# Moving the prefix sums of chunk states from VectorE to ScalarE and GpSimd, and reordering two turns and one result

**Profiler page.** The page is one execution under the profiler, slowest core; times in us unless marked ns, Lnnn a source line. Parts: engine busy times, 40 slices in busy tenths (PEclk is TensorE's granted clock), DMA queues, the critical chain, the costliest instruction groups (busy, mean ns, idle before and its releaser), DMA issues.

```text
span 1668.1 us, 38471 instructions
## 1 busy us (share of the span) xinstructions
PE 1607.0 (96%) x12676; PEld 1447.9 (87%) x12676; DVE 1360.9 (82%) x3105; ACT 883.0 (53%) x1618; POOL 736.9 (44%) x678
## 2 busy tenths in 40 slices
PE   6799999999999999999999999999999999999988
PEld 3689998888999888999988899988889998889877
DVE  2888888888888888888888888888888888888852
ACT  3455555555555555555565555556555555555533
POOL 1544445444444544444454444444444444444310
PEclk9899999999999999999999999999999999999999
DMA  8000000000000000000000000000000000000042
GB/s 224 4 5 13 12 10 8 13 8 13 13 11 11 8 13 8 13 13 10 12 8 9 12 13 13 10 13 8 8 13 13 13 10 8 13 8 13 10 131 80
DMA packets 45092, 34.40 MB, mean 21 GB/s; under 512 B 10320, under 2 KB 40976, under 8 KB 44880
## 3 DMA queue, kind: packets, MB, share of 16 engines
q1 hardware_dynamic: 40976, 29.94, 6.5%
q0 software_dynamic: 4096, 4.20, 1.4%
HBM read 21.24 MB, written 12.88 MB: 20 GB/s over the span
## 4 chain that ended last, share of the span: by engine, by line
PE 85%; DVE 8%; issue 3%; ACT 3%; DMA 1%; POOL 0%; ACTq 0%; DVEq 0%; POOLq 0%
PE resid L959 15%; PE ring L895 11%; PE resid L926 7%; PE ring L947 6%; PE ring L907 6%; PE ring L911 4%; PE ring L949 4%; PE ring L864 4%; PE ring L876 3%; PE ring L831 3%; PE ring L832 3%; PE ring L827 3%; PE ring L828 2%; PE ring L937 2%; DVE rot_c L1201 2%
## 5 line engine op out<-in xcount | busy, mean ns | idle before, releaser
L514 POOL TENSOR_TENSOR q_t<-rot_c,rot_s 128x512 f32<-128x512 f32 x192 | 245.1, 1277 | 273.6 <-DVE rot_s L1202 270.1
L514 POOL TENSOR_TENSOR kr<-rot_c,rot_s 128x512 f32<-128x512 f32 x192 | 243.9, 1277 | 229.3 <-DVE rot_s L1197 229.3
L959 PE MATMUL resid<-fc,hid 128*128 128x192 f32 x1536 | 271.1, 329 | 0.0
L959 PEld LDWEIGHTS resid<-fc,hid 128*128 128x128 f32 x1536 | 249.4, 190 | 8.1 <-issue 5.3
L674 ACT ACTIVATE hid<-ring,fc_b 128x512 f32<-128x512 f32 x192 | 132.1, 688 | 149.5 <-PE ring L949 146.0
L895 PE MATMUL ring<-q_t,k_t 128*128 128x128 f32 x1536 | 190.5, 277 | 0.0
L895 PEld LDWEIGHTS ring<-q_t,k_t 128*128 128x128 f32 x1536 | 179.3, 192 | 5.8 <-issue 5.5
L614 ACT ACTIVATE k_t<-ring 128x512 f32<-128x512 f32 x192 | 104.5, 598 | 146.8 <-PE ring L864 146.8
L947 PE MATMUL ring<-x_t,fc_hi 128*128 128x512 f32 x576 | 177.6, 417 | 1.4 <-DVE x_t L1292 1.4
L596 ACT ACTIVATE v<-ring 128x384 f32<-128x384 f32 x128 | 59.4, 490 | 189.0 <-PE ring L839 189.0
L1202 DVE TENSOR_TENSOR rot_s<-rot_s,sin_q 128x512 f32<-128x512 f32 x192 | 153.6, 800 | 0.0
(11 more groups left out here) (157 smaller groups left out, 3490.3 us busy)
## 6 DMA issues: line engine op xcount, KB each, us to landing
out<-res SPq DMA_DIRECT2D x32, 192.0 KB, 2.0
out<-res SPq DMA_DIRECT2D x32, 96.0 KB
out<-res SPq DMA_DIRECT2D x32, 91.5 KB
emb<-in_table,ids POOLq DMA_INDIRECT x128
sin_q<-in_sin_t SPq DMA_DIRECT2D x6, 256.0 KB, 7.1
sin_k<-in_sin_t SPq DMA_DIRECT2D x3, 512.0 KB, 6.8
sin_k<-in_ain_t SPq DMA_DIRECT2D x4, 384.0 KB, 5.1
sin_q<-in_ain_t SPq DMA_DIRECT2D x4, 384.0 KB, 6.7
```

Of the source, the lines that this page charges most:

```text
L514: nc.gpsimd.tensor_tensor(o, rot_c[:, n % 3, :], rot_s[:, n % 3, :], ALU.add).then_inc(s_rot, 1)
L959: last = mm(hb[t // 2][:, (t % 2) * D:(t % 2 + 1) * D], hid[:, m, t * P:(t + 1) * P], fc2[:, m, :], start=False, stop=m == NF - 1, skip_gr ...
```

**Starting point.**

- median of 3 runs: 1670.2 us (1668.38 to 1672.67)
- profiled execution, time: 1669.97 us
- its span: 1668.1 us
- granted TensorE clock, mean: 0.991
- TensorE matmul busy: 1607.0 us, 96%
- VectorE busy: 1360.9 us, 82%
- ScalarE busy: 883.0 us, 53%
- GpSimd busy: 736.9 us, 44%

**Task.**

```python
Q, K = xpos(x @ Wq), xpos(x @ Wk)              # 6 heads of 128, rotated
V = x @ Wv                                     # 6 heads of 64
out = ((Q @ K.T) * 128**-0.5 * decay_mask) @ V # causal, per head
g = groupnorm(out) * gn_weight + gn_bias       # moments per head over all tokens
h = h + (g * silu(x @ Wg)) @ Wo
h = h + ffn(layernorm(h))                      # gelu, 768 hidden; class rows apart
```

**Change tried.** The sums go from VectorE to two engines: ScalarE copies the three chunk products out of PSUM in one instruction, and GpSimd adds them in SBUF, two additions in place. On ScalarE the copies of pairs 1 and 2 stand between the copy of an attention output and the second swap of query halves. In TensorE's order `turn_states` of pair 0 goes behind `turn_x2`, that of pair 1 behind `hidden(b, 2)`; ScalarE's and the ring's order follow. The second `result` goes ahead of the last head moments on VectorE.

```diff
-    jobs += scores[0] + [gate(0), states[0]] + [("x2_t_ready", c, 2, BACK) for c in range(2)] + [rotary(1, 2), rotary(1, 3), outs[0], sums[1]]
-    jobs += [hidden(0), rotary(2, 0), hidden(1), gate(1)] + turned[1] + [states[1], gn(0)]
-    jobs += [hidden(2), rotary(2, 1), hidden(3), ("emb_t_ready", 0, 1, NEXT)] + scores[1]
+    jobs += scores[0] + [gate(0)] + [("x2_t_ready", c, 2, BACK) for c in range(2)] + [states[0], rotary(1, 2), rotary(1, 3), outs[0], sums[1]]
+    jobs += [hidden(0), rotary(2, 0), hidden(1), gate(1)] + turned[1] + [gn(0)]
+    jobs += [hidden(2), states[1], rotary(2, 1), hidden(3), ("emb_t_ready", 0, 1, NEXT)] + scores[1]
...
+            def state_sums(i, p):                      # GpSimd
+                pool.wait_ge(s_raw, NP * i + p + 1)
+                for c in range(1, NT - 1):
+                    if c > 1:
+                        pool.wait_ge(s_sum, 6 * i + 2 * p + c - 1)
+                    nc.gpsimd.tensor_tensor(sums[:, p % 2, c, :], sums[:, p % 2, c, :], sums[:, p % 2, c - 1, :], ALU.add)\
+                        .then_inc(s_sum, 1)
...
                 rotate(i, 1, 0)
                 rotate(i, 1, 1)
+                state_sums(i, 0)
                 if has_next:
                     pool.wait_ge(s_ln1, 4 * (i + 1))
                     gather(i + 1)
                 rotate(i, 1, 2)
                 rotate(i, 1, 3)
+                state_sums(i, 1)
                 rotate(i, 2, 0)
...
                 rotate(i, 2, 3)
+                state_sums(i, 2)
...
+            def chunk_states_evac(i, p):               # ScalarE
+                if p == 2:
+                    act.wait_ge(s_sumT, NP * i + 1)
+                elif later(i):
+                    act.wait_ge(s_sumT, NP * i - (0 if p == 0 else 1))
+                act.wait_ge(s_kv, NP * i + p + 1)
+                nc.scalar.activation(sums[:, p % 2, :, :].rearrange("p c f -> p (c f)"),
+                                     bank_of("chunk_states_ready", p)[:, 0:(NT - 1) * P], ACT.Copy).then_inc(s_raw, 1)
...
                 if has_back:
-                    x2_norm(b)
+                    x2_norm(b, (0, 1))
+                chunk_states_evac(i, 0)
+                if has_back:
+                    x2_norm(b, (2, 3))
                 gate_tanh(i, 0)
+                if has_back:
+                    x2_evac(b)
                 state_evac(i, 0)
-                if has_back:
-                    x2_evac(b)
                 swap_halves(i, 1, 0)
                 att_evac(i, 0)
+                chunk_states_evac(i, 1)
                 swap_halves(i, 1, 1)
...
                 keys_evac(i, 1)
+                if has_back:
+                    gelu(b, 2)
                 state_evac(i, 1)
-                if has_back:
-                    gelu(b, 2)
...
                 att_evac(i, 1)
+                chunk_states_evac(i, 2)
                 swap_halves(i, 2, 1)
...
                 project_gate(i, 0)                     # TensorE
+                if has_back:
+                    turn_x2(b)
                 turn_states(i, 0)
-                if has_back:
-                    turn_x2(b)
...
                 turn_keys(i, 1)
+                gn_moments(i, 0)
+                if has_back:
+                    hidden(b, 2)
                 turn_states(i, 1)
-                gn_moments(i, 0)
-                if has_back:
-                    hidden(b, 2)
...
                 rotary(i, 1, 1)                        # VectorE
-                state_sums(i, 0)
...
                 rotary(i, 1, 2)
-                state_sums(i, 1)
                 rotary(i, 1, 3)
...
                 channel_statistics(i, 1)
-                state_sums(i, 2)
                 rotary(i, 2, 3)
...
                 channel_statistics(i, 2)
+                if has_back:
+                    result(b, 1)
                 head_moments(i, 2)
-                if has_back:
-                    result(b, 1)
```

More of the change, by code:

```diff
@@ L53, in ring_jobs @@
     turned = [[("k_t_ready", 2 * p + j, 2 * NP, 0) for j in range(2)] for p in range(NP)]
-    sums = [("state_sums", 3 * p + 2, 3 * NP, 0) for p in range(NP)]
+    sums = [("chunk_states_ready", p, NP, 0) for p in range(NP)]
     states = [("state_ready", p, NP, 0) for p in range(NP)]
@@ L229, in build @@
         s_kv = sem("kv_products")
+        s_raw = sem("chunk_states_ready")
         s_sum = sem("state_sums")
@@ L263, in build @@
         by_name = {"rotary_products": s_rotm, "v_ready": s_v, "gate_ready": s_gate, "k_t_ready": s_t,
-                   "state_sums": s_sum, "state_ready": s_state, "probs_ready": s_prob, "att_ready": s_att,
+                   "chunk_states_ready": s_raw, "state_ready": s_state, "probs_ready": s_prob, "att_ready": s_att,
                    "emb_t_ready": s_embt, "ln1_steps": s_ln1, "norm_t_ready": s_normt,
@@ L651, in h2_class_rows, with x2_norm @@
                 nc.scalar.activation(h2_cls[:, :], hb[0][0:NCLS, 0:D], ACT.Copy).then_inc(s_h2c, 1)
[L653 to L658, removed]
+            def x2_norm(b, tiles=range(NT)):
+                if 0 in tiles:
+                    if later(b):
+                        act.wait_ge(s_xc, 16 * b)
+                        act.wait_ge(s_x2T, 2 * b)
+                    act.wait_ge(s_ln2, 10 * b + 10)
+                for t in tiles:
                     nc.scalar.activation(x2[:, t, :], hb[t // 2][:, (t % 2) * D:(t % 2 + 1) * D], ACT.Identity,
@@ L685, in body @@
                 if has_back:
-                    x2_norm(b)
+                    x2_norm(b, (0, 1))
+                chunk_states_evac(i, 0)
+                if has_back:
+                    x2_norm(b, (2, 3))
                 gate_tanh(i, 0)
-                state_evac(i, 0)
                 if has_back:
                     x2_evac(b)
+                state_evac(i, 0)
                 swap_halves(i, 1, 0)
                 att_evac(i, 0)
+                chunk_states_evac(i, 1)
                 swap_halves(i, 1, 1)
@@ L698, in body @@
                 keys_evac(i, 1)
-                state_evac(i, 1)
                 if has_back:
                     gelu(b, 2)
+                state_evac(i, 1)
                 if has_back:
@@ L871, in key_values @@
                     pe.wait_ge(s_v, NT * (i + 1))
-                o = take(pe, i, "state_sums", 3 * p + 2)
+                o = take(pe, i, "chunk_states_ready", p)
                 for c in range(NT - 1):
@@ L880, in turn_states @@
             def turn_states(i, p):
-                pe.wait_ge(s_sum, 9 * i + 3 * p + 3)
+                pe.wait_ge(s_sum, 6 * i + 2 * p + 2)
                 o = take(pe, i, "state_ready", p)
@@ L974, in body @@
                 project_gate(i, 0)
-                turn_states(i, 0)
                 if has_back:
                     turn_x2(b)
+                turn_states(i, 0)
                 project(i, 1, 2)
@@ L988, in body @@
                 turn_keys(i, 1)
-                turn_states(i, 1)
                 gn_moments(i, 0)
@@ L992, in body @@
                     hidden(b, 2)
+                turn_states(i, 1)
                 project(i, 2, 1)
@@ L1209, in gate_product @@
                     .then_inc(s_gate, 1)
[L1211 to L1223, removed]
             def mask(i, p):
@@ L1350, in body @@
                 channel_statistics(i, 2)
-                head_moments(i, 2)
                 if has_back:
                     result(b, 1)
+                head_moments(i, 2)
                 head_factors(i, 2)
```

**Estimate beforehand.** TensorE was taken to bound the loop; the terms gave 0.6 to 0.7 us per turn, some 20 us over 31 turns, plus perhaps a few microseconds from pair 0: 1692 us, between 1671 and 1709 us.

**Outcome.** Slower: a run takes 1.6% more time than it did.

| | before | after |
|---|---|---|
| median | 1669.42 us (4 runs, 1668.38 to 1672.67) | 1697.33 us (4 runs, 1696.75 to 1698.35) |
| ratio after / before, 95% interval | | 1.0164 (1.0147 to 1.0182) |
| span of the profiled execution | 1668.1 us | 1695.3 us |
| one turn of the loop | 48.93 us | 49.76 us |
| granted TensorE clock, mean | 0.991 | 0.990 |

The kernel became 27.9 us slower. A turn of the loop grew by 0.83 us (the first weight load of `hidden(b, 2)` stands at 812.08 and 861.84 us), and 31 turns of that are 25.7 us: the loss recurs in every turn. The clock is the same.

What follows compares the result with a forecast made beforehand.

Steps and rivals of the forecast that it cites:

- ScalarE's copy of pair 1's chunk states, ahead of the second swap of query halves, makes rotary (1, 3) 0.5 us later: On ScalarE, a 0.48 us copy ahead of the second swap delays rotary (1, 3), channel statistics and rotary (2, 0) about 0.5 us.
- `hidden(2)`, which now takes the bank that rotary (2, 0) reads, starts 0.3 us later: On TensorE, hidden(2) starts about 0.3 us later: 0.5 us less the 0.2 us the moments took in between.
- VectorE's relief brings nothing: VectorE's 0.9 us saving per pair does not advance rotary (1, 3); rival: 20.0 us wait vanishes, near 1650 us (0.18 faster).
- A few more microseconds from pair 0, whose state copy stands behind two x2 copies: On ScalarE, pair 0's state copy comes close to when outputs(0) wants it; may cost a few more microseconds.
- The turn of pair 1, 0.36 us, no longer fills the wait: On TensorE, pair 1's three transposes, 0.36 us, stood ahead of the wait and partly filled it; now they follow it.
- The earlier result brings nearly nothing: Removes 0.33 us of waiting for the second residual, but last output products still wait for gating ending at 831.72 us.

**Why the time and its main reason were right, and two terms were not.**

The prediction was 1692 us, between 1671 and 1709, slower; 1697.3 us was measured, 27.9 us more than before.

The main cause: the change delays rotary (1, 3), VectorE's rotation of the queries of pair 1's second head, by 0.81 us in the turn (9.12 us behind the first weight load of pair 0's scores, before 8.31). TensorE needs the PSUM banks that this rotary and rotary (2, 0) behind it read, so its turn grows by 0.83 us, in 31 turns 25.7 us of the 27.9. The delay has two sources that hide each other. One is ScalarE's order, in two places. The other is GpSimd's additions. With ScalarE's order mended alone (the second swap ahead of the copy of pair 1's chunk states, and pair 0's state copied between the two x2 copies) the kernel took 1690.4 us; with the additions left out alone, 1694.0 us; with both, 1667.8 us, level with the kernel before (ratio 0.9997, 0.9985 to 1.0010). Each source is enough for most of the loss.

- *ScalarE's copy of pair 1's chunk states, ahead of the second swap of query halves, makes rotary (1, 3) 0.5 us later.* Right. The start of rotary (1, 3) went from 3.72 to 4.22 us behind the first weight load of `outputs(0)`. With the additions left out, moving the copy behind the swap shortened the turn by 0.48 to 0.49 us, 15 us over 31 turns.
- *`hidden(2)`, which now takes the bank that rotary (2, 0) reads, starts 0.3 us later.* Right: counted from `outputs(0)` it starts at 8.14 us, before at 7.86. But its wait did not grow: it is 25.7 us in all, where the head moments waited 26.4 us before. The new waiting stands earlier, at the second gate projection, for the bank of rotary (1, 3): 20.5 us, before 2.3 us.
- *VectorE's relief brings nothing.* Right. Its busy time fell from 1360.9 to 1284.5 us, and its idle time ahead of the first query product, ended by ScalarE's swap, rose from 23.7 to 85.8 us. Even with the additions left out altogether and ScalarE mended, the kernel was only level with the one before.
- *A few more microseconds from pair 0, whose state copy stands behind two x2 copies.* Right in kind, too small: this is a term that was mis-sized. With the additions left out, copying the state between the two x2 copies shortened the turn by 0.30 to 0.31 us, over 9 us in 31 turns; in time it was 11.0 to 12.5 us (1694.0 to 1682.9, and 1680.3 to 1667.8).
- *The turn of pair 1, 0.36 us, no longer fills the wait.* Less the 0.2 us of the moments that now stand ahead of the wait, the sum counted some 0.16 us per turn, 5 us, for it. Putting the turn back, with the additions out and both ScalarE orders mended, shortened the traced turn by 0.10 us and the time by 0.3 us, inside the intervals. That it costs time is not shown. This term was too large if anything and pair 0's too small, so that the sum came as close as it did is in part luck.
- *The earlier result brings nearly nothing.* The trace bears it out: the 10.5 us of waiting for the result went away, and the last output products now wait 9.1 us for the gating. It was not run by itself.
- *What the sum left out: GpSimd.* The additions of pair 0 take 1.0 us ahead of the gather, so GpSimd's rotation of (1, 2), an addition of two 128x512 tiles, starts 1.15 us later in the turn. There it meets VectorE's product of two SBUF operands. With both ScalarE orders mended that product took 1.27 us, not 0.68. In the changed kernel itself this limit is tied with ScalarE's (the rotation ends at 858.53 us and the product begins at 858.53), so leaving it out did not spoil the number; it would have spoiled any advice to mend ScalarE's order alone. That the two end together was luck for the sum.

Where VectorE's product began while the rotation was still running, with ScalarE's swap put first, with the state copied earlier and with both, it took 1.06, 0.78 and 1.27 us in place of 0.68, and each time ended 0.56 us after the rotation. The Trainium skill, on the page "SBUF — State Buffer", section "SBUF: two separate sides", says that VectorE operations with two SBUF inputs and GpSimd operations that read SBUF share a port pair that one of them holds for a whole instruction. The traces agree: 0.68 us when the rotation had ended, 1.27 us when it had not.

**What to carry to other kernels.**

Before moving work to idle engines, look in the timeline at what stands behind the new place in the receiving engine's order, and who waits for that; a half-empty engine (ScalarE 53%, GpSimd 44% busy) can still be late at the one point that counts. When an edit gives back much less than its term, look for a second limit that ends at the same instant, and test both together as well as each alone. What GpSimd is given also shifts its later instructions, and those can hold up VectorE (1.27 us in place of 0.68).

**What the runs showed of the hardware.**

A GpSimd addition of 128x128 f32 took 457 ns (median) where one of 128x512 took 1277 ns: a quarter of the data for a third of the time. With the fourth gather moved behind GpSimd's rotation of (1, 2), so that the next rotation came later, a VectorE instruction on one element per partition took 1.19 us in place of 0.41 and ended with that rotation (808.28 and 808.26 us): this small operation, its operands in SBUF, lost 0.78 us, more than its own length.
